# Value matmuls in pairs of steps and contexts through device memory in an attention stage

## The chip, the cores and the metric

The kernel runs on one NeuronCore of a Trainium2 chip. The metric is the device time of one execution in microseconds; three runs of the kernel before took 2110.3 to 2114.45 us, median 2111.44.

## What is computed

A two-layer tower over 4 sequences of 1024 tokens with 256 channels: embedding and layer norm, an RWKV mixer, a mixture of experts (two of eight), then a self-attention of 16 heads of 16 channels, and a second mixture of experts. The change touches the self-attention alone:

```python
def step(carry, kv):
    num, den = carry
    k_blk, v_blk = kv                                  # blocks of 256 keys
    s_blk = jnp.einsum('bhqd,bhkd->bhqk', q, k_blk) * scale
    m = jnp.max(s_blk, axis=-1, keepdims=True)         # of this block
    e = jnp.exp(s_blk - m)
    num = num + jnp.einsum('bhqk,bhkd->bhqd', e, v_blk)
    den = den + jnp.sum(e, axis=-1, keepdims=True)
...
return num / den
```

The result, times an output matrix, is added to the residual `h`. Each block of 256 keys is shifted by its own maximum, and the sums are added up without a correction.

## The kernel before

`attention` (line 1521) works through 16 groups, four heads of one sequence each. A group has 16 steps: two halves of 512 queries by eight tiles of 128 keys. All engines run the same order of groups, written out by hand with counting semaphores: group 0, a loop of four turns over three groups (`over_groups`), and three more.

Two pipelines share TensorE (PE). The first finds maxima a group ahead. `score` (L1688) multiplies 128 queries with 512 keys into one of three banks of PSUM (`at_pr`, `RING = 3`), and VectorE (DVE) takes two maxima per query from it (`largest`, L1815, called scans here). There are 64 of these units in a group, four in each step, 20 units ahead of the group being computed. GpSimd (POOL) splits the maxima into bf16 parts (`split_maxima`), PE turns them into rows (`turn_rows`, L1695), ScalarE (ACT) copies the rows (L1775), and SyncE (SP) places them by DMA under the queries. So a matmul with 108 rows gives scores less the maximum.

The second pipeline is that matmul: `key_scores` (L1702) gives, for four heads, 128 keys by 512 queries in four banks (`at_pk`); ACT takes the exponential of two heads at a time (`exps`, L1782) into `at_ex`, a buffer of two steps; and `values` (L1712) multiplies with the values, one head to each strip of 32 columns of the array, into one bank (`at_pv`). A column of ones beside the values gives the denominator. In a step PE issues score, two key matmuls, two scores, two key matmuls, one score, and then the values of the step before.

After eight steps the bank holds a half group of contexts, channels by queries. ACT copies it (`copy_ctx`, L1788), PE turns it in four pieces into a bank of the same ring (`turn_ctx`, L1720, at steps 2 and 10), and DVE takes the reciprocal of the denominators and multiplies (`divide`, L1823 and L1826) into `ctx_all`. The ring is one sequence of banks: scores, row turns (steps 1, 5, 9, 13) and context turns take them in turn, and each waits until the bank three places back has been read (`bank_free`).

`attention_out` (L1851) then gathers the contexts of a sequence on DVE (L1928), turns them on PE (L1887), copies them on ACT (L1918), multiplies them with the output matrix (L1898) and adds to `h` on DVE (L1939).

Of the kernel before, what the change touches and what calls it, by code (L numbers as in the profile page):

```python
# [1140 lines left out]
RING = 3  # L1141
VH = HD + 1
# [378 lines left out]
def attention(nc, st, qk_dram, in_k, rows_in, parts_out):  # L1521
# [3 lines left out]
    ctx_all, mx, qs, ks, vs, mp, stage, identb = (st[x] for x in ("ctx_all", "mx", "qs", "ks", "vs", "mp", "stage", "identb"))  # L1525
    with ExitStack() as ctx:
        sb, pb, sem = allocators(nc, ctx)
        ex = sb("at_ex", [P, 2 * GH * CHUNK], F32)
        raw = sb("at_raw", [P, CHUNK], F32)
        den = sb("at_den", [P, GH * GH], F32)  # L1530
# [18 lines left out]
        ctx_turned = sem("at_ctx_turned")  # L1549
        den_ready = sem("at_den_ready")  # L1550
        ctx_read = sem("at_ctx_read")
# [11 lines left out]
        for s in range(STEPS):  # L1563
            ORDER += [("S", A_STEP * s + k) for k in range(A_STEP)]
            if s == 2:
                ORDER.append(("C", 1))
            if s == 10:
                ORDER.append(("C", 0))
            if s in TURN_ROWS:
                ORDER.append(("T", TURN_ROWS[s]))  # L1570
# [33 lines left out]
        def _(sp):  # L1604
# [19 lines left out]
            for v in (NU - 1, NU):  # L1624
                for j in range(GH):
                    rows(LOOPS, v, j)

        @block.gpsimd
        def _(pool):
            pool.memset(zero[:, :], 0.0).then_inc(zero_set, 1)  # L1630
            pool.wait_ge(zero_set, 1)
            pool.sem_inc(split, GH)

            def splits(i, v):

                if is_first(i, v):
                    return
                for j in range(GH):
                    need(pool, maxed, i, v - 1, UNITS, (j + 1) * 2 * TB)
                    need(pool, rows_turned, i, v, GH, j + 1 - GH)  # L1640
                    need(pool, split, i, v, GH, j)
                    split_maxima(pool, zero[:, :], neg[:, :], rem[:, :], mx[:, j * TB * NB:(j + 1) * TB * NB],
                                 mp[:, j * TB * MROWS:(j + 1) * TB * MROWS], own, i * (4 * GH * NU) + 4 * (GH * (v - 1) + j), split)

            over_groups(pool, splits)

        @block.tensor
        def _(pe):
            pe.sem_inc(rows_turned, GH)

            def exists(i, v, item):
# [3 lines left out]
                if kind == "T":  # L1655
                    return not beyond(i, v + 1)
                return not (k == 1 and is_first(i, v))

            def read_out(i, v, item):
# [5 lines left out]
                elif kind == "T":  # L1665
                    need(pe, rows_copied, i, v + 1, GH, k + 1)
                else:
                    need(pe, ctx_read, i, v - k, 2, k + 1)
# [37 lines left out]
            def values(i, v, s):  # L1706
# [4 lines left out]
                for j in range(GH):  # L1711
                    last = pe.matmul(ps_v[32 * j:32 * j + 32, :], vs[u][:, kt * VT + j * VH:kt * VT + j * VH + 32],  # L1712
                                     ex[:, (s % 2) * GH * CHUNK + j * CHUNK:(s % 2) * GH * CHUNK + (j + 1) * CHUNK],
                                     start=(kt == 0), stop=(kt == TB - 1), skip_group_check=True)
                last.then_inc(pv_done, 1)

            def turn_ctx(i, v, half, r):
                need(pe, pv_copied, i, v, 2, half + 1)
                for t in range(CHUNK // P):
                    last = pe.transpose(ps_r[:, r * CHUNK + t * P:r * CHUNK + (t + 1) * P], raw[:, t * P:(t + 1) * P],  # L1720
                                        st["ident"][:, :])
                last.then_inc(ctx_turned, 1)
# [6 lines left out]
            def group(i, v):  # L1729
# [7 lines left out]
                for s in range(STEPS):  # L1737
# [24 lines left out]

            over_groups(pe, group)
            values(LOOPS, NU, STEPS - 1)
            pe.wait_ge(maxed, (GROUPS - 1) * UNITS)
            pe.wait_ge(rows_copied, GROUPS * GH)
            pe.wait_ge(ctx_read, 2 * GROUPS - 1)
            turn_ctx(LOOPS, NU, 1, bank(NU + 1, PLACE["C", 1]))

        @block.scalar  # L1770
        def _(act):
# [35 lines left out]
        def _(dve):  # L1807
# [10 lines left out]
            def divide(i, v, half, r):  # L1818

                need(dve, ctx_turned, i, v, 2, half + 1)  # L1820
                need(dve, ctx_read, i, v, 2, half)
                strips = ps_r[:, r * CHUNK:(r + 1) * CHUNK].rearrange("p (t j c) -> p (t j) c", j=GH, c=32)
                dve.reciprocal(den[:, :].unsqueeze(2), strips[:, :, HD:HD + 1]).then_inc(den_ready, 1)  # L1823
                need(dve, den_ready, i, v, 2, half + 1)
                at = i * (NU * TB * GCH) + (v * TB + half * TB // 2) * GCH
                dve.tensor_tensor(ctx_all[:, ds(at, CHUNK // P * GCH)].rearrange("p (t c) -> p t c", c=HD),  # L1826
                                  strips[:, :, 0:HD], den[:, :].unsqueeze(2).to_broadcast([P, GH * GH, HD]),
                                  ALU.mult).then_inc(ctx_read, 1)

# [3 lines left out]
            def group(i, v):  # L1833
                for s in range(STEPS):
# [3 lines left out]
                    if s == 2 and not is_first(i, v):  # L1838
                        divide(i, v - 1, 1, bank(v, PLACE["C", 1]))
                    if s == 10 and is_first(i, v):  # L1840
                        for k in range(2):
                            dve.wait_ge(parts_out[k], B * C * 32)
                    if s == 10:
                        divide(i, v, 0, bank(v, PLACE["C", 0]))

            over_groups(dve, group)
            divide(LOOPS, NU, 1, bank(NU + 1, PLACE["C", 1]))
            dve.wait_ge(ctx_read, 2 * GROUPS)

def attention_out(nc, st, wo):  # L1851

    h, ident, ctx_all = (st[x] for x in ("h", "ident", "ctx_all"))
    with ExitStack() as ctx:
        sb, pb, sem = allocators(nc, ctx)
        w_sb = sb("ao_w", [P, C * D], F32)
        stage = sb("ao_stage", [P, TB * D], F32)
        ct = sb("ao_ct", [P, 2 * C * S], F32)
        ps_t = pb("ao_pt", [P, 4 * CHUNK], F32)
        ps_o = pb("ao_po", [P, 2 * CHUNK], F32)  # L1860
        w_in = sem("ao_w_in")
        staged = sem("ao_staged")
        turned = sem("ao_turned")
        ct_ready = sem("ao_ct_ready")
# [3 lines left out]
        Q = C * NC  # L1868
        G = TB // 2

        def ct_of(b, c, lo, n):
            return ct[:, (b % 2 * C + c) * S + lo:(b % 2 * C + c) * S + lo + n]

        @block.sync
        def _(sp):
            sp.dma_start(w_sb[:, :].rearrange("p (c n) -> p c n", c=C), wo.rearrange("(c p) n -> p c n", p=P)).then_inc(w_in, 16)

        @block.tensor
        def _(pe):
            def turn(b):  # L1880
# [311 lines left out]
```

## Time and profile before

| | |
|---|---|
| median of three runs | 2111.44 us |
| the profiled execution | 2107.06 us, span 2105.3 us |
| mean granted clock of TensorE | 0.874 |
| PE busy | 1624.2 us (77%) |
| DVE busy | 1372.3 us (65%) |
| ACT busy | 956.5 us (45%) |
| POOL busy | 389.0 us (18%) |
| attention, first key matmul to last exponential | 961.2 to 1717.2 us |
| output projection, last add | 1770.45 us |

Busy times are sums over stages with different limits, so they don't say what bounds one stage. Matmuls are pipelined: the record of one lasts 0.38 us, and the next starts 0.22 us after it. The starts tell the pace, therefore, not the durations. "PEld" is the weight load, which runs beside PE.

### The profile page before, as it was taken

The page shows a single profiled execution, that of the slowest core. Times are in us where ns is not written, and L with a number is a line of the kernel's source. Part 1 is how long each engine was busy: PE and PEld are TensorE (multiplying, and loading weights), DVE is VectorE, ACT ScalarE, POOL GpSimd, SP SyncE. Part 2 cuts the span into 40 slices and gives each one's busy share as a digit, 9 for nine tenths or more (in the row PEclk, how much of TensorE's full clock was granted, in tenths as well). Part 3 has the DMA queues.
Part 4 walks back from the last instruction along what each step waited for, and adds up shares of the span by engine and source line. Part 5 has one row for each costly group of instructions (what it writes and reads, how often), then busy time and mean ns, then how long its engine had stood idle before and what let it go on. Part 6 is the DMA issues. An engine that isn't in the chain of part 4 may idle for free. (4 is left out here: it accounts for less than half of the span.)

```text
span 2105.3 us, 30869 instructions
## 1 busy us (share of the span) xinstructions
PE 1624.2 (77%) x8719; PEld 937.7 (45%) x8720; DVE 1372.3 (65%) x2714; ACT 956.5 (45%) x1218; POOL 389.0 (18%) x614
## 2 busy tenths in 40 slices
PE   0065543758999947779999999999999986628992
PEld 0033322757999933342332332332333236618992
DVE  5779988573444435868887887887888615473222
ACT  0145443103444423445776766776777761103440
POOL 7300000004555530001111111111111100003551
PEclk9977766658999977998999999999999998557996
DMA  3000000512222246550222332322222001501225
GB/s 113 20 0 0 0 0 0 185 55 79 70 70 71 68 127 175 115 130 7 39 38 39 50 53 38 48 39 39 38 38 38 3 6 41 200 0 43 71 70 177
DMA packets 82385, 126.09 MB, mean 60 GB/s; under 512 B 18868, under 2 KB 47284, under 8 KB 82100
## 3 DMA queue, kind: packets, MB, share of 16 engines
q1 hardware_dynamic: 67672, 82.61, 17.6%
q0 software_dynamic: 14592, 41.96, 6.6%
q8 instruction: 65, 1.06, 0.2%
q14 instruction: 56, 0.46, 0.1%
HBM read 78.65 MB, written 39.85 MB: 56 GB/s over the span
## 5 line engine op out<-in xcount | busy, mean ns | idle before, releaser
L1815 DVE TENSOR_REDUCE mx<-at_pr 128x2 f32<-128x512 f32 x960 | 606.5, 685 | 82.6 <-PE at_pr L1688 80.6
L1782 ACT ACTIVATE at_ex<-at_pk 128x1024 f32<-128x1024 f32 x512 | 499.5, 1021 | 205.9 <-PE at_pk L1702 203.4
L1688 PE MATMUL at_pr<-at_k,at_q 96*128 96x512 bf16 x960 | 338.8, 389 | 11.2 <-issue 6.8
L1702 PE MATMUL at_pk<-at_q,at_k 108*128 108x512 bf16 x1024 | 307.4, 382 | 5.4 <-issue 4.0
L1712 PE MATMUL at_pv<-at_ex,at_v 128*32 128x512 f32 x2048 | 275.3, 610 | 0.4 <-ACT at_ex L1782 0.4
L924 POOL DMA_INDIRECT x_xin<-xn,x_rows_now x112 | 108.7, 971 | 666.3 <-DVE x_rows_now L1002 633.7
L967 PE MATMUL x_ph<-x_xt,x_w_now 128*128 128x128 f32 x1792 | 221.6, 278 | 0.0
L967 PEld LDWEIGHTS x_ph<-x_xt,x_w_now 128*128 128x128 f32 x1792 | 212.5, 194 | 0.1
L976 PE MATMUL x_py<-l_w_sb,x_hidt 128*128 x896 | 211.8, 379 | 0.0
L1688 PEld LDWEIGHTS at_pr<-at_k,at_q 96*128 96x128 bf16 x960 | 95.2, 99 | 246.3 <-DVE mx L1815 135.6
L1055 ACT ACTIVATE x_w_now<-l_w_sb 128x1024 f32 x112 | 118.2, 1057 | 149.1 <-PEq L47 130.2
L976 PEld LDWEIGHTS x_py<-l_w_sb,x_hidt 128*128 128x128 f32 x896 | 161.8, 190 | 17.7 <-issue 0.4
L1702 PEld LDWEIGHTS at_pk<-at_q,at_k 108*128 108x128 bf16 x1024 | 97.5, 98 | 111.5 <-ACT at_ex L1782 19.8
L931 POOL DMA_INDIRECT y<-x_yout,x_rows_now x112 | 110.6, 988 | 177.2 <-DVE x_rows_now L1002 138.6
L1159 POOL TENSOR_TENSOR at_neg<-at_zero,mx 128x32 f32<-128x32 f32 x60 | 15.1, 252 | 612.1 <-DVE mx L1815 612.1
L359 PE MATMUL rw_pp<-rw_mix,rw_w 128*128 128x512 f32 x192 | 92.8, 643 | 27.7 <-DVE rw_mix L455 23.2
L1065 ACT ACTIVATE x_hidt<-x_hid 128x512 f32<-128x512 f32 x72 | 45.4, 630 | 145.2 <-DVE x_hid L1014 145.2
L346 PE MATMUL rw_pt<-ident,rw_xn 128*128 128x128 f32 x64 | 15.2, 427 | 117.1 <-ACT rw_xn L398 117.1
L1014 DVE TENSOR_TENSOR x_hid<-x_ph,x_b 128x512 f32<-128x512 f32 x72 | 49.8, 692 | 84.5 <-PE x_ph L967 84.5
L371 PE MATMUL rw_po<-rw_w,rw_out 128*128 128x256 f32 x128 | 38.9, 478 | 80.9 <-DVE rw_out L496 80.9
L1027 DVE COPY x_yout<-x_py 128x256 f32<-128x256 f32 x40 | 17.0, 424 | 113.9 <-PE x_py L976 113.9
L1712 PEld LDWEIGHTS at_pv<-at_ex,at_v 128*32 128x32 f32 x2048 | 40.5, 108 | 106.6 <-issue 97.2
(259 smaller groups left out, 1966.5 us busy)
## 6 DMA issues: line engine op xcount, KB each, us to landing
l_w_sb<-in_L_ffn_W SPq DMA_DIRECT2D x32, 512.0 KB, 9.8
qk_groups<-qk_parts SPq DMA_DIRECT2D x32, 384.0 KB, 4.6
at_q<-qk_groups SPq DMA_DIRECT2D x96, 128.0 KB, 4.2
at_k<-qk_groups SPq DMA_DIRECT2D x96, 128.0 KB, 6.6
xn<-g_xn SPq DMA_DIRECT2D x8, 1024.0 KB, 4.4
c_y<-y POOLq DMA_DIRECT2D x16, 512.0 KB, 5.3
at_v<-v_all SPq DMA_DIRECT2D x16, 272.0 KB, 8.0
c_y<-y SPq DMA_DIRECT2D x4, 1024.0 KB, 9.8
```

What stands on the lines that cost most here:

```text
L359: last = pe.matmul(ps_p[:, (k % 2) * CHUNK:(k % 2 + 1) * CHUNK], weight(i, c, d * P, P), mixed(i, c, m * CHUNK, CHUNK), start=(c == 0), st ...
L924: pool.indirect_dma_start(out=slot(xin, c, X4, D), out_offset=None, in_=xn_dram, in_offset=bass.IndirectOffsetOnAxis(ap=rows_now[:, 2 * (c ...
L931: pool.indirect_dma_start(out=y_dram, out_offset=bass.IndirectOffsetOnAxis(ap=rows_now[:, 2 * (c % X8) + 1:2 * (c % X8) + 2], axis=0), in_ ...
L967: last = pe.matmul(ps_h[:, (c % 2) * HID + m * P:(c % 2) * HID + (m + 1) * P], w1_now[:, at:at + P], xt[:, (c % 2) * D + k * P:(c % 2) * D ...
L976: last = pe.matmul(ps_y[:, (c % 2) * CHUNK:(c % 2) * CHUNK + D], hidt[:, (c % 2) * HID + k * P:(c % 2) * HID + (k + 1) * P], w2_sb[:, ds(e ...
L1014: dve.tensor_tensor(by(slot(hid, c, 2, HID)), by(slot(ps_h, c, 2, HID)), b1_all[:, ds(e * HC, HC)].unsqueeze(2).to_broadcast([P, HC, P]), ...
L1055: act.activation(slot(w1_now, c, 2, C * HID), w1_sb[:, ds(e * (C * HID), C * HID)], ACT.Copy).then_inc(w1_ready, 1)
L1688: pe.matmul(ps_r[:, r * CHUNK:(r + 1) * CHUNK], qs[u][0:QROWS, j * S + t * P:j * S + (t + 1) * P], ks[u][0:QROWS, j * S + half * CHUNK:j * ...
L1702: last = pe.matmul(ps_k[:, j * CHUNK:(j + 1) * CHUNK], ks[u][:, j * S + kt * P:j * S + (kt + 1) * P], qs[u][:, j * S + half * CHUNK:j * S ...
L1712: last = pe.matmul(ps_v[32 * j:32 * j + 32, :], vs[u][:, kt * VT + j * VH:kt * VT + j * VH + 32], ex[:, (s % 2) * GH * CHUNK + j * CHUNK:( ...
L1782: act.activation(ex[:, at:at + 2 * CHUNK], ps_k[:, pair * 2 * CHUNK:(pair + 1) * 2 * CHUNK], ACT.Exp).then_inc(exp_done, 1)
L1815: dve.tensor_reduce(mx[:, to:to + 2], ps_r[:, r * CHUNK:(r + 1) * CHUNK] .rearrange("p (k c) -> p k c", c=KEYS), AX_X, ALU.max).then_inc(m ...
```

## The change

It does three things. First, `values` is called on even steps only, for the two steps before, and `at_ex` holds four steps (`EX = 4`) in place of two. Second, the context turn and the division leave the loop: ACT copies a half group into one of two halves of `at_raw` (one step later than before), and POOL stores it by DMA to `contexts` in device memory, channel by channel. Third, `attention_out` loads contexts that lie there as the projection needs them, with no gather, turn or copy: denominators of a sequence are loaded as 128 x 128, inverted, stored, and loaded again spread over the 16 channels of each head; DVE multiplies, and PE projects out of four banks in place of two. Those of the first three sequences, and the load of the first, are put at the end of `attention`; the last one's are in `attention_out`.

```diff
+EX = 4
@@ attention, PE
-                    if s > 0:
+                    if s % 2 == 0 and s > 0:
+                        values(i, v, s - 2)
                         values(i, v, s - 1)
-                    elif not is_first(i, v):
+                    elif s == 0 and not is_first(i, v):
+                        values(i, v - 1, STEPS - 2)
                         values(i, v - 1, STEPS - 1)
-                    for item in (("C", 1),) if s == 2 else (("C", 0),) if s == 10 else ():
-                        bank_free(i, v, item)
-                        if exists(i, v, item):
-                            turn_ctx(i, v - item[1], item[1], bank(v, PLACE[item]))
@@ attention, ACT
-                need(act, pv_done, i, v, STEPS, s - 1)
-                at = (s % 2) * GH * CHUNK + pair * 2 * CHUNK
+                need(act, pv_done, i, v, STEPS, s + 1 - EX)
+                at = (s % EX) * GH * CHUNK + pair * 2 * CHUNK
...
-                need(act, ctx_turned, i, v, 2, half)
-                act.activation(raw[:, :], ps_v[:, :], ACT.Copy).then_inc(pv_copied, 1)
+                need(act, ctx_out[half], i, v, 16, 0)
+                act.activation(raw[:, half * CHUNK:(half + 1) * CHUNK], ps_v[:, :], ACT.Copy).then_inc(pv_copied, 1)
...
-                    if s == 0 and not is_first(i, v):
+                    if s == 1 and not is_first(i, v):
                         copy_ctx(i, v - 1, 1)
-                    if s == TB:
+                    if s == TB + 1:
                         copy_ctx(i, v, 0)
@@ attention, POOL
+            def store(i, v, half):
+                need(pool, pv_copied, i, v, 2, half + 1)
+                to = ctx_dram[ds(i * (NU * GH) + v * GH, GH)].rearrange("j r s -> (j r) s")
+                pool.dma_start(to[:, half * CHUNK:(half + 1) * CHUNK], raw[:, half * CHUNK:(half + 1) * CHUNK]).then_inc(ctx_out[half], 16)
...
+                    if j == 1 and not is_first(i, v):
+                        store(i, v - 1, 1)
+                    if j == GH - 1:
+                        store(i, v, 0)
@@ attention, DVE: divide() and its calls at s == 2 and s == 10 are gone
@@ new, called on SP
+def load_denominators(sp, st, ctx_dram, b, arrived):
+    sp.dma_start(st["dens"][:, b * P:(b + 1) * P], ctx_dram[b * HEADS:(b + 1) * HEADS, HD, :]).then_inc(arrived, 16)
+def store_reciprocals(sp, st, rden_dram, b, stored):
+    sp.dma_start(rden_dram[b * HEADS:(b + 1) * HEADS, :].rearrange("h (a q) -> (h a) q", q=P),
+                 st["dens"][:, b * P:(b + 1) * P]).then_inc(stored, 16)
+def load_contexts(sp, ct, rb, ctx_dram, rden_dram, b, arrived):
+    for c in range(C):
+        lo = b * HEADS + c * (HEADS // C)
+        sp.dma_start(ct[:, c * S:(c + 1) * S], ctx_dram[lo:lo + HEADS // C, 0:HD, :]).then_inc(arrived, 16)
+        sp.dma_start(rb[:, c * S:(c + 1) * S],
+                     rden_dram[lo:lo + HEADS // C, :].unsqueeze(1).to_broadcast([HEADS // C, HD, S])).then_inc(arrived, 16)
@@ attention_out, SP
+            for half in range(2):
+                sp.wait_ge(ctx_out[half], GROUPS * 16)
+            load_denominators(sp, st, ctx_dram, LAST, den_in)
+            load_contexts(sp, ct1, rb1, ctx_dram, rden_dram, 1, out_in[1])
+            sp.wait_ge(inverted, 1)
+            store_reciprocals(sp, st, rden_dram, LAST, rden_out)
+            sp.wait_ge(rden_out, B * 16)
+            for b in range(2, B):
+                sp.wait_ge(out_ready, (b - 1) * G)
+                load_contexts(sp, ct[b % 2], rb[b % 2], ctx_dram, rden_dram, b, out_in[b % 2])
@@ attention_out, DVE
+            def divide(b):
+                dve.wait_ge(out_in[b % 2], (b // 2 + 1) * 2 * C * 16)
+                t = ct[b % 2]
+                dve.tensor_tensor(t[:, :], t[:, :], rb[b % 2][:, :], ALU.mult).then_inc(divided, 1)
+            divide(0)
+            dve.wait_ge(den_in, (B + 1) * 16)
+            lo = LAST * P
+            dve.reciprocal(den[:, lo:lo + P], den[:, lo:lo + P]).then_inc(inverted, 1)
             for b in range(B):
                 if b < B - 1:
-                    gather(b + 1)
+                    divide(b + 1)
```

PE, two steps of the attention, the second with a row turn behind it. Before (the scores are L1688, the key matmuls L1702, the values L1712, the row turn L1695):

```order
L1688 MATMUL at_pr<-at_k,at_q 128x512
L1702 MATMUL at_pk<-at_q,at_k 128x512 x2
L1688 MATMUL at_pr<-at_k,at_q 128x512 x2
L1702 MATMUL at_pk<-at_q,at_k 128x512 x2
L1688 MATMUL at_pr<-at_k,at_q 128x512
L1712 MATMUL at_pv<-at_ex,at_v 32x512 x4
L1695 MATMUL at_pr<-at_identb,at_mp 96x128
L1688 MATMUL at_pr<-at_k,at_q 128x512
L1702 MATMUL at_pk<-at_q,at_k 128x512 x2
```

The same place of the changed kernel (scores L1718, key matmuls L1732, values L1742, row turn L1725), from a value block to the next:

```order
L1742 MATMUL at_pv<-at_ex,at_v 32x512 x8
L1718 MATMUL at_pr<-at_k,at_q 128x512
L1732 MATMUL at_pk<-at_q,at_k 128x512 x2
L1718 MATMUL at_pr<-at_k,at_q 128x512 x2
L1732 MATMUL at_pk<-at_q,at_k 128x512 x2
L1718 MATMUL at_pr<-at_k,at_q 128x512
L1725 MATMUL at_pr<-at_identb,at_mp 96x128
L1718 MATMUL at_pr<-at_k,at_q 128x512
L1732 MATMUL at_pk<-at_q,at_k 128x512 x2
L1718 MATMUL at_pr<-at_k,at_q 128x512 x2
L1732 MATMUL at_pk<-at_q,at_k 128x512 x2
L1718 MATMUL at_pr<-at_k,at_q 128x512
```

The value matmuls of the odd step have moved behind those of the even one; the row turn now stands between two runs of scores, with no value matmuls ahead of it.

SP, from the last stage of attention on, of the changed kernel (L1524 loads denominators, L1529 stores reciprocals, L1537 and L1538 load contexts and spread reciprocals; the two branches are the change of stage):

```order
L1524 DMA dens<-contexts 128x1x128 x3
L1529 DMA reciprocals<-dens 128x128 x3
L1537 DMA ct<-contexts 128x1x1024
L1538 DMA rb<-reciprocals 128x1x1024
L1537 DMA ct<-contexts 128x1x1024
L1538 DMA rb<-reciprocals 128x1x1024
L1547 UNCONDITIONAL_BRANCH
L1869 UNCONDITIONAL_BRANCH
L1524 DMA dens<-contexts 128x1x128
L1537 DMA ao_ct<-contexts 128x1x1024
L1538 DMA ao_rb<-reciprocals 128x1x1024
```

None of these stood there before; SP had one load of the output matrix, now ahead of them.

## Rows read from the trace of the kernel before

**Rows 1.** Busy us by engine, PE's clock and DMA in one stretch of attention.

```profile
1200.00:1248.00 48.00, 47.90 (x277) 15.26 (x274) 42.23 (x70) 33.51 (x39) 6.58 (x22) 1.00 0.29 42
```

**Rows 2.** Timeline of one step: start us, us, engine, line, tiles, count, [idle before].

```profile
1199.43 0.61 PE L1712 MATMUL at_pv<-at_ex,at_v 128*32 128x512 f32 x4
...
1199.97 0.39 PE L1688 MATMUL at_pr<-at_k,at_q 96*128 96x512 bf16 x1
...
1200.40 2.54 DVE L1815 TENSOR_REDUCE mx<-at_pr 128x2 f32<-128x512 f32 x4 [0.30 <-PE at_pr L1688]
...
1201.50 0.38 PE L1688 MATMUL at_pr<-at_k,at_q 96*128 96x512 bf16 x1
...
1201.81 1.07 PE L1712 MATMUL at_pv<-at_ex,at_v 128*32 128x512 f32 x8
...
1202.81 0.39 PE L1688 MATMUL at_pr<-at_k,at_q 96*128 96x512 bf16 x1
```

**Rows 3.** Timeline ahead of the first group, where scores and scans run alone.

```profile
949.88 3.08 DVE L1815 TENSOR_REDUCE mx<-at_pr 128x2 f32<-128x512 f32 x5 [5.73 <-PE at_pr L1688]
...
951.22 0.10 PEld L1688 LDWEIGHTS at_pr<-at_k,at_q 96*128 96x128 bf16 x1 [0.49 <-DVE mx L1815]
```

**Rows 4.** Timeline: context copy, row turn and copy, context turn; then a group later.

```profile
1203.75 1.94 ACT L1782 ACTIVATE at_ex<-at_pk 128x1024 f32<-128x1024 f32 x2 [0.90 <-PE at_pk L1702]
...
1205.86 0.60 ACT L1788 ACTIVATE at_raw<-at_pv 128x512 f32<-128x512 f32 x1 [0.17 <-PE at_pv L1712]
...
1208.48 0.26 PE L1695 MATMUL at_pr<-at_identb,at_mp 128*96 128x128 bf16 x1
...
1208.57 0.38 PE L1688 MATMUL at_pr<-at_k,at_q 96*128 96x512 bf16 x1
...
1208.85 0.27 ACT L1775 ACTIVATE at_stage<-at_pr 96x128 bf16<-96x128 bf16 x1 [0.41 <-PE at_pr L1695]
...
1211.40 0.65 PE L1720 MATMUL at_pr<-ident,at_raw 128*128 128x128 f32 x4
...
1250.87 1.02 ACT L1782 ACTIVATE at_ex<-at_pk 128x1024 f32<-128x1024 f32 x1 [0.90 <-PE at_pk L1702]
```

**Rows 5.** Timeline of two steps of the last group, without scores.

```profile
1690.71 1.04 PE L1702 MATMUL at_pk<-at_q,at_k 108*128 108x512 bf16 x4
...
1691.35 3.90 ACT L1782 ACTIVATE at_ex<-at_pk 128x1024 f32<-128x1024 f32 x4 [0.51 <-PE at_pk L1702]
...
1692.67 1.28 PE L1702 MATMUL at_pk<-at_q,at_k 108*128 108x512 bf16 x4
...
1694.88 0.39 PE L1702 MATMUL at_pk<-at_q,at_k 108*128 108x512 bf16 x1
```

**Rows 6.** Timeline from the last value matmuls to the last add of the projection.

```profile
1717.31 1.06 PE L1712 MATMUL at_pv<-at_ex,at_v 128*32 128x512 f32 x8 [0.36 <-ACT at_ex L1782]
...
1718.44 0.60 ACT L1788 ACTIVATE at_raw<-at_pv 128x512 f32<-128x512 f32 x1 [1.19 <-PE at_pv L1712]
...
1721.55 0.41 SPq L1876 DMA_DIRECT2D ao_w<-in_L_attn_w_o  x1
...
1721.60 1.43 DVE L1928 COPY ao_stage<-ctx_all 128x512 f32<-128x512 f32 x4 [1.03 <-PEq L47]
...
1731.77 7.37 PE L1898 MATMUL ao_po<-ao_w,ao_ct 128*128 128x256 f32 x32
...
1769.76 0.69 DVE L1939 TENSOR_TENSOR h<-h,ao_po 128x512 f32<-128x512 f32 x1 [1.04 <-PE ao_po L1898]
```

**Rows 7.** Transfers: POOL's issue, its landing, and DMA in two stretches (as rows 1).

```profile
L1296 POOL DMA_DIRECT2D c_y<-y x16: 748/750/806, 763.1 to 839.5; - x16
...
c_y<-y POOLq DMA_DIRECT2D x16, 512.0 KB, 5.3
...
775.00:780.00 5.00, 0.00 (x0) 0.00 (x0) 4.79 (x17) 0.20 (x1) 1.50 (x2) 0.50 0.67 212
...
1815.00:1820.00 5.00, 5.00 (x25) 5.00 (x25) 0.00 (x0) 0.00 (x0) 0.00 (x0) 0.50 1.07 365
```

More of the change, by code:

```diff
@@ L1626, in _ @@
                     rows(LOOPS, v, j)
+            sp.dma_start(st["wo_sb"][:, :].rearrange("p (c n) -> p c n", c=C), wo.rearrange("(c p) n -> p c n", p=P)).then_inc(den_in, 16)
+            for half in range(2):
+                sp.wait_ge(ctx_out[half], (B - 1) * (GROUPS // B) * 16)
+            for b in range(B - 1):
+                load_denominators(sp, st, ctx_dram, b, den_in)
+            sp.wait_ge(inverted, B - 1)
+            for b in range(B - 1):
+                store_reciprocals(sp, st, rden_dram, b, rden_out)
+            sp.wait_ge(rden_out, (B - 1) * 16)
+            load_contexts(sp, st["ct0"], st["rb0"], ctx_dram, rden_dram, 0, out_in[0])
         @block.gpsimd
@@ L1763, in _ @@
             over_groups(pe, group)
+            values(LOOPS, NU, STEPS - 2)
             values(LOOPS, NU, STEPS - 1)
[L1765 to L1768, printed above, removed]
         @block.scalar
@@ L1837, in group, with attention_out @@
                             largest(i, v, k, PLACE["S", k])
[L1838 to L1844, printed above, removed]
-            over_groups(dve, group)
[L1847 to L1853, printed above, removed]
+            over_groups(dve, group)
+            dve.wait_ge(den_in, B * 16)
+            for b in range(B - 1):
+                lo = b * P
+                dve.reciprocal(st["dens"][:, lo:lo + P], st["dens"][:, lo:lo + P]).then_inc(inverted, 1)
+def attention_out(nc, st, ctx_dram, rden_dram, ctx_out, den_in, rden_out, out_in):
+    h, ct0, rb0, den, w_sb = (st[x] for x in ("h", "ct0", "rb0", "dens", "wo_sb"))
     with ExitStack() as ctx:
         sb, pb, sem = allocators(nc, ctx)
[L1856 to L1864, printed above, removed]
+        ct1 = sb("ao_ct", [P, C * S], F32)
+        rb1 = sb("ao_rb", [P, C * S], F32)
+        ps_o = pb("ao_po", [P, 4 * CHUNK], F32)
+        inverted = sem("ao_inverted")
+        divided = sem("ao_divided")
         out_ready = sem("ao_out_ready")
@@ L1905, in _ @@
             for b in range(B):
                 if b < B - 1:
-                    turn(b + 1)
-                project(b)
-        @block.scalar
-        def _(act):
-            for b in range(B):
-                if b >= 2:
-                    act.wait_ge(out_ready, (b - 1) * G)
-                for q in range(Q):
-                    c, half = q // NC, q % NC
-                    act.wait_ge(turned, b * Q + q + 1)
-                    act.activation(ct_of(b, c, half * CHUNK, CHUNK), ps_t[:, q * CHUNK:(q + 1) * CHUNK],
-                                   ACT.Copy).then_inc(ct_ready, 1)
@@ L1921, in _ @@
-        @block.vector
-        def _(dve):
-            def gather(b):
-                need(dve, turned, b * Q)
-                for k in range(GROUPS // B):
-                    at = (b * (GROUPS // B) + k) * TB * GCH
-                    last = dve.tensor_copy(stage[:, :].rearrange("p (n g c) -> p n g c", g=GROUPS // B, c=GCH)[:, :, k, :],
-                                           ctx_all[:, at:at + TB * GCH].rearrange("p (n c) -> p n c", c=GCH))
-                last.then_inc(staged, 1)
-            gather(0)
-            for b in range(B):
-                if b < B - 1:
-                    gather(b + 1)
+                    divide(b + 1)
@@ L2088, in tower @@
     y1 = nc.dram_tensor("y1", [T + TILES1 * P, D], F32).ap()
+    ctx_dram = nc.dram_tensor("contexts", [B * HEADS, 32, S], F32).ap()
+    rden_dram = nc.dram_tensor("reciprocals", [B * HEADS, S], F32).ap()
     qk_dram = nc.dram_tensor("qk_groups", [GROUPS, 2, PARTS, GCH, S], BF16).ap()
```

104 lines of the change are left out of this document (35 added, 69 removed).

## The prediction

> **What bounds the kernel now.** The page's first two parts put the attention stage at 961 to 1718 us of a 2105.3 us span; the change touches this stage and the output projection behind it (to 1770 us), nothing else. I read first the busy times of a stretch of that stage, then the timeline of single steps, because a share of busy time does not say which wait ends last.
>
> In the stretch [rows 1] PE is busy 47.90 of 48 us at granted clock 1.00, the upper of its two levels (2.4 GHz), DVE 42.23 and ACT 33.51. One step [rows 2] starts with a score at 1199.97 and the next at 1202.81: 2.84 us. Eight score and key matmuls go out 0.22 us apart (1199.97 to 1201.50 for seven gaps), the value matmuls follow the last score after 0.31 and hold PE for 1.00 until the next score. Their second half starts 0.54 before that score (1199.43), so the first half takes 0.46. DVE starts the first scan 0.43 after its score and idles 0.30 per step, waiting for PE. So today PE sets the pace, and the value matmuls cost two changeovers per step: about 0.09 going in (0.31 against 0.22) and 0.54 against 0.46 or less going out.
>
> DVE is a close second. Fed without a break, it starts a scan every (3.08 - 0.68) / 4 = 0.60 us, and a score that waits for a bank starts 0.06 after the scan that frees it (949.88 + 0.60 + 0.68 = 951.16, then 951.22) [rows 3]. Four scans are 2.40 of 2.84 us, and only three banks lie between the two engines.
>
> **Part 1, pairs of value matmuls, while there are scores.** By the orders above, PE now issues eight scores and eight key matmuls, then the eight value matmuls of two steps (two records of each in the trace). Two value blocks together: 3 x 0.46 + 0.54 = 1.92 instead of 2.00, and one entry of 0.09 less: PE gains 0.17 per pair if nothing else waits. But something else waits. Walk the pair from its first score at 0, with the banks empty, score k+3 needing scan k:
> - Scans start at 0.43, 1.07, 1.67, 2.27, 2.87 (score + 0.43, or previous + 0.60) and end 0.68 later: 1.11, 1.75, 2.35, 2.95, 3.55.
> - Score 5 would go at 1.75, goes at 1.81. Score 6 at 2.46. Score 7 is due at 2.68 and needs scan 4: 3.01. Two key matmuls, score 8 at 3.67, values at 3.98, and 1.92 more: the pair lasts 5.90 against 5.68 today, **+0.22**. DVE, meanwhile, runs dry during the 1.92 us block and cannot make it up.
> - Four pairs of the eight in a group also hold a turn of row maxima, which takes a bank of the ring. Today it costs 0.09 (1208.48 to 1208.57) [rows 4]. Now the ring moves on by one: score 5 needs scan 3 (2.41), score 6 scan 4 (3.06), score 7 the turn's copy, score 8 at 3.93: 6.16 against 5.77, **+0.39**. In two of these four the ACT copy of the contexts (0.60) stands between the exponentials and the turn's 0.27 copy [rows 4]: the exponentials start at about 0.9 and 1.9, and if each copy waited for the end before it, they would end near 3.7, score 7 go at 3.75 and the pair last 6.6. ACT starts an instruction a little before the last one has ended (pitch 0.96 for 1.02 us, [rows 5]), so between 6.16 and 6.6 I take 6.4, **+0.6**.
>
> Gone in exchange are the context turn on PE, reciprocal and product on DVE, twice a group. A group lasts 1250.87 - 1203.75 = 47.12 us [rows 4]; less 16 x 2.84 and 4 x 0.09 this leaves 1.32 for both. Per group: 4 x 0.22 + 2 x 0.39 + 2 x 0.6 - 1.32 = +1.54. Scores are issued through 14 groups and 11 of the next 16 steps, 14.7 groups: **+23 us**.
>
> Kept at nothing: the store of the contexts by POOL (0.75 of its time, [rows 7]) twice a group, in front of a split of maxima that is not due for two steps; POOL is busy 6.58 of 48 us [rows 1]. If POOL came late, the turn behind it would. The four buffers of exponentials only remove waits: a buffer is reused after its values, two steps on. The loop's three back edges, with their refetch, stay. Three denominator loads, their reciprocals and the first context load stand on SP and DVE behind the last scores, beside the last group's 36 us.
>
> **Part 2, the last 21 steps, without scores.** There two steps take 1694.88 - 1690.71 = 4.17 us [rows 5] and ACT is nearly full: four exponentials in 3.90, pitch (3.90 - 1.02) / 3 = 0.96. In a pair both blocks' 1.92 come in one piece, while only two pairs of key banks are there to feed ACT. From the first key matmul at 0: exponentials at 0.64 (as from 1690.71 to 1691.35) and 1.60, ended at 1.66 and 2.62; the second step's key pairs wait for them (1.72 and 2.68), values at 2.68 + 0.22 + 0.31 = 3.21, end 5.13. That is +0.96 for 10.5 pairs, +10.1; two context turns less (1.32) and ACT's context copies, which now hold up exponentials (0.60 each), cancel: **+10**.
>
> **Part 3, the projection.** Today the last value matmuls end at 1717.31 + 1.06 = 1718.37 and the last add at 1770.45: 52.1 us, of it four projections (7.37 for the first, 7 taken for the later ones) and in between gathers, turns and copies [rows 6]. Now, from the end of the values as 0: copy to 0.7, POOL's store until 1.5, change of stage 1.03, so DVE and PE begin at 2.5. Batch 0 is loaded; its product over 128x2048 is an estimate of 2.5 (four times the 0.69 of an add over 512 columns would be 2.8). PE will have been idle until then, and a granted clock of 0.50, the lower level, does occur in busy stretches [rows 7]; at it the projection would take twice as long, so I give the first one 8.5: 5 to 13.5. The store lands about 3.5 after its issue (512 KB on that queue took 5.3), 4.3. SP then issues five loads at 0.41 each, and 2.1 MB take 5.7 us at the 365 GB/s that the weight loads reach [rows 6, 7]: batch 1 is there at 13, its product ends at 15.5, PE waits for one add and projects from 16.2 to 23.1. The last reciprocals go out behind batch 1's transfer, in time for batch 2, which SP starts at 13.5 (its buffer is free) and which lands 8 later, 21.5; product to 24, projection 24.7 to 31.6. Batch 3 starts when batch 1 is projected, 23.1, lands at 31, product 33.5, projection 34.2 to 41.1, last add 41.8. **-10 us.** Bounds: nothing hidden but the projections, 39 (-13); loads at the 212 GB/s of the loads for the combination [rows 7], 10 us each, 49 (-3).
>
> The Trainium skill, "DMA: Bandwidth & Descriptors", section on the anatomy of one SWDGE DMA, fits 2.0 us plus the bytes at 436 GB/s. For the 256 KB store that is 2.6 where I take 3.5 from the row, and the stage would end 0.9 us earlier. The trace does not agree for 512 KB, 5.3 against 3.2, so the row stands.
>
> **Sum.** 23 + 10 - 10 = **+23**. The profiled execution took 2107.06 us (span 2105.3), which gives 2130; it lies 4.4 below the median of 2111.44, and against that the forecast is **2134**. What the trace does not show is how long two value blocks take in one piece. From below, four halves at twice the 0.22 of a score matmul give 1.76, 0.16 less in each of 127 pairs or 20 us; from above two whole blocks, 2.00, 10 us more. I take 1.92, since a second block should start as the second half of one does.
>
> **Rivals.**
> - *Faster: PE stays the pacer.* Were the ring of banks no limit, each of 127 pairs would gain 0.17 to 0.24, the context turns their 1.32 a group, the projection its 10: 22 + 21 + 10 = -53, 2058 against the median. It decides by whether scan 4 is done when score 7 is due, at 2.68; that needs scans 0.49 apart, and the row says 0.60. The Trainium skill, "TensorEngine Tiling (Array Packing)", section Tiling Modes, says that changing the tiling mode drains TensorE; by that rule alone the change is a gain. The trace agrees with the rule: 0.31 into and 0.54 out of the value matmuls [rows 2]. It is the cover, DVE's three banks, that I hold against it. Chance 0.11.
> - *No change.* Value blocks at 1.76 and the projection at its best: 23 - 20 - 3 = 0. Chance 0.10.
> - *Slower still: the round trip eats the projection's gain*, with loads at 212 GB/s or the store late: 2141 to 2152. For it: nothing else but transfers paces batches 1 to 3. Against: the weight loads held 365 GB/s, and the row with 212 is one of loads that waited for DVE in between. Chance 0.14.
> - *It does not do what it says:* excluded by the orders above for the pairs; the turns are gone.
>
> My own case, slower by 4 to 30 us (2116 to 2141), has 0.65. About 0.2%, 4.2 us, can be told from no change. So faster 0.11, same 0.10, slower 0.79. The range from 2109 to 2152 takes in both bounds of the value blocks and of the loads, and leaves out the faster rival.
>
> **What would show it.** In the profile after: a group of 48 to 49 us instead of 47.12; scans of DVE in rows of eight with one idle of 0.8 to 1.1 us instead of two of 0.30; the score at place 7 of a pair starting about 3.0 after the first, released by DVE; pairs of about 5.1 in the last 21 steps; from the last values to the last add about 42. Groups under 46 us, or PE without a wait for DVE in a pair, would make the prediction wrong; a tail over 50 would make part 3 wrong.

## The result, and the profile after

The changed kernel takes **2133.0 us** (median of four runs, 2131.7 to 2137.24), the kernel before in the same comparison 2110.88 (2110.3 to 2114.45): a ratio of 1.0105, with a 95% interval of 1.0086 to 1.0123. The forecast was 2134, slower. The total agrees; its parts do not all agree. The profiled execution has a span of 2131.8 us against 2105.3, and its 26.5 us more divide so:

| stage | before | after | difference | predicted |
|---|---|---|---|---|
| start to first key matmul (code unchanged) | 961.2 | 963.7 | +2.6 | 0 |
| groups while there are scores, without back edges | 692.3 | 712.1 | +19.8 | +23 |
| the loop's three back edges, over a usual group | 17.4 | 11.9 | -5.5 | 0 |
| last 21 steps | 47.5 | 53.7 | +6.2 | +10 |
| end of the values to last add | 52.07 | 59.71 | **+7.6** | **-10** |
| behind the last add (code unchanged) | 334.8 | 330.6 | -4.2 | 0 |

The stretch behind the last add has two lengths in the eleven profiles of this document: 330.2 to 330.6 us in four of them and 334.3 to 334.9 in seven, without a change to its code. So its -4.2 is not shown to be the work of the change.

The busy times of the stretch of [rows 1], in the changed kernel (same columns):

```profile
1200.00:1248.00 48.00, 46.14 (x260) 15.05 (x256) 39.11 (x65) 32.40 (x39) 7.19 (x22) 1.00 0.28 53
```

PE was busy 47.90 of 48 us and has idle time now, at the same granted clock 1.00; DVE does less too (39.11 for 42.23). Neither is full, so they wait for each other. The timeline of one plain pair, which answers to [rows 2], says where:

```profile
1267.99 0.39 PE L1718 MATMUL at_pr<-at_k,at_q 96*128 96x512 bf16 x1
...
1268.42 4.93 DVE L1833 TENSOR_REDUCE mx<-at_pr 128x2 f32<-128x512 f32 x8 [1.45 <-PE at_pr L1718]
...
1271.02 0.39 PE L1718 MATMUL at_pr<-at_k,at_q 96*128 96x512 bf16 x1 [0.15 <-DVE mx L1833]
...
1271.68 0.38 PE L1718 MATMUL at_pr<-at_k,at_q 96*128 96x512 bf16 x1
1271.98 1.92 PE L1742 MATMUL at_pv<-at_ex,at_v 128*32 128x512 f32 x16
...
1273.84 0.39 PE L1718 MATMUL at_pr<-at_k,at_q 96*128 96x512 bf16 x1
```

Score 7 goes 3.03 us after the first, released by a scan, score 8 at 3.69, the values at 3.99, and the pair ends at 5.85, where two steps before took 5.68. The eight scans stand in one row, and DVE is idle 1.45 ahead of it. The next pair has a row turn, and its row of scans starts after 0.92; it lasts 6.12. The pair with row turn and context copy follows one later:

```profile
1285.81 0.39 PE L1718 MATMUL at_pr<-at_k,at_q 96*128 96x512 bf16 x1
...
1288.57 0.60 ACT L1806 ACTIVATE at_raw<-at_pv 128x512 f32<-128x512 f32 x1
...
1289.05 0.28 ACT L1793 ACTIVATE at_stage<-at_pr 96x128 bf16<-96x128 bf16 x1
...
1290.36 1.92 PE L1742 MATMUL at_pv<-at_ex,at_v 128*32 128x512 f32 x16
...
1292.21 0.39 PE L1718 MATMUL at_pr<-at_k,at_q 96*128 96x512 bf16 x1
```

The row copy stands behind the context copy on ACT, the values go 4.55 after the first score instead of 3.99, and the pair lasts 6.40 (two of the expectations below take 6.33 for it). The pairs of half a group, 5.85, 6.12, 5.85 and 6.40, add up to 24.2; a group takes 48.47 instead of 47.12 (exponentials of two groups start at 1210.13 and 1258.60, as in [rows 4]).

Two steps without scores, as in [rows 5]:

```profile
1727.71 1.04 PE L1732 MATMUL at_pk<-at_q,at_k 108*128 108x512 bf16 x4
1728.35 3.77 ACT L1800 ACTIVATE at_ex<-at_pk 128x1024 f32<-128x1024 f32 x4 [0.81 <-PE at_pk L1732]
...
1730.88 1.92 PE L1742 MATMUL at_pv<-at_ex,at_v 128*32 128x512 f32 x16
...
1732.74 1.04 PE L1732 MATMUL at_pk<-at_q,at_k 108*128 108x512 bf16 x4
```

They take 5.03 instead of 4.17, and ACT, which was idle for 4.17 - 3.90 = 0.27 of them, is now idle for 5.03 - 3.77 = 1.26. Last the projection, which answers to [rows 6]:

```profile
1740.40 1.06 PE L1742 MATMUL at_pv<-at_ex,at_v 128*32 128x512 f32 x8 [0.60 <-ACT at_ex L1800]
1741.53 0.60 ACT L1806 ACTIVATE at_raw<-at_pv 128x512 f32<-128x512 f32 x1 [1.19 <-PE at_pv L1742]
1742.42 0.54 POOL L1662 DMA_DIRECT2D contexts<-at_raw  x1 [15.87 <-ACT at_raw L1806]
1746.85 2.29 DVE L1901 TENSOR_TENSOR ct<-ct,rb 128x2048 f32<-128x2048 f32 x1 [44.30 <-PEq L47]
...
1747.85 0.61 SPq L1537 DMA_DIRECT2D ao_ct<-contexts  x1
...
1749.20 9.90 PE L1891 MATMUL ao_po<-wo_sb,ct 128*128 128x256 f32 x32 [7.73 <-DVE ct L1901]
...
1762.81 2.29 DVE L1901 TENSOR_TENSOR ao_ct<-ao_ct,ao_rb 128x2048 f32<-128x2048 f32 x1 [11.95 <-DMA ao_rb<-reciprocals]
1762.99 0.63 SPq L1537 DMA_DIRECT2D ct<-contexts  x1
...
1765.85 10.09 PE L1891 MATMUL ao_po<-wo_sb,ao_ct 128*128 128x256 f32 x32 [6.75 <-DVE h L1913]
...
1778.18 2.29 DVE L1901 TENSOR_TENSOR ct<-ct,rb 128x2048 f32<-128x2048 f32 x1 [10.69 <-DMA rb<-reciprocals]
...
1790.26 2.29 DVE L1901 TENSOR_TENSOR ao_ct<-ao_ct,ao_rb 128x2048 f32<-128x2048 f32 x1 [7.40 <-DMA ao_rb<-reciprocals]
...
1793.30 7.14 PE L1891 MATMUL ao_po<-wo_sb,ao_ct 128*128 128x256 f32 x32 [2.84 <-DVE h L1913]
```

Each of the three later products ends a wait for DMA. From the first load's issue to the product it takes 1762.81 - 1747.85 = 15.0 us for batch 1 and 1778.18 - 1762.99 = 15.2 for batch 2, where the prediction had about 8. Two stretches in the columns of [rows 1]:

```profile
1748.00:1757.00 9.00, 7.80 (x24) 6.45 (x25) 2.09 (x2) 0.00 (x0) 0.00 (x0) 0.63 0.49 142
...
1763.00:1776.00 13.00, 10.09 (x32) 8.11 (x32) 4.49 (x5) 0.00 (x0) 0.00 (x0) 0.66 0.46 149
```

Hardly anything but the loads moves there, at 142 and 149 GB/s, with the DMA engines busy about half of the time. The granted clock of 0.63 and 0.66 is a mean: it is at the lower level first (0.50 from 1747 to 1752, and from 1765.8 to 1770) and at the upper later (1.00 from 1757 to 1759.2). So the first two projections last 9.90 and 10.09 us, where the last one, at 1.00, lasts 7.14.

### The profile page after: what moved, and what is told of

Same layout as the page of the kernel before. It is cut to its first block and busy times, and to the rows that moved or that the text cites. A ratio compares the mean times of both kernels' runs of the same rounds, so it can differ in the third digit from the quotient of the medians.

```text
span 2131.8 us, 30410 instructions
## 1 busy us (share of the span) xinstructions
PE 1596.0 (75%) x8527; PEld 924.1 (43%) x8528; DVE 1345.8 (63%) x2642; ACT 935.6 (44%) x1202; POOL 407.0 (19%) x646
## 5 line engine op out<-in xcount | busy, mean ns | idle before, releaser
L1833 DVE TENSOR_REDUCE mx<-at_pr 128x2 f32<-128x512 f32 x960 | 592.9, 683 | 146.6 <-PE at_pr L1718 146.4
L1718 PE MATMUL at_pr<-at_k,at_q 96*128 96x512 bf16 x960 | 343.6, 388 | 39.3 <-DVE mx L1833 23.7
L1732 PE MATMUL at_pk<-at_q,at_k 108*128 108x512 bf16 x1024 | 305.0, 380 | 10.1 <-ACT at_ex L1800 9.7
L1742 PE MATMUL at_pv<-at_ex,at_v 128*32 128x512 f32 x2048 | 249.3, 604 | 0.6 <-ACT at_ex L1800 0.6
L1718 PEld LDWEIGHTS at_pr<-at_k,at_q 96*128 96x128 bf16 x960 | 91.6, 96 | 305.6 <-DVE mx L1833 202.4
L1732 PEld LDWEIGHTS at_pk<-at_q,at_k 108*128 108x128 bf16 x1024 | 95.4, 98 | 97.1 <-ACT at_ex L1800 26.9
L1742 PEld LDWEIGHTS at_pv<-at_ex,at_v 128*32 128x32 f32 x2048 | 54.1, 109 | 125.9 <-issue 94.1
L346 PE MATMUL rw_pt<-ident,rw_xn 128*128 128x128 f32 x64 | 15.2, 427 | 117.2 <-ACT rw_xn L398 117.2
```

The costliest lines, as they stand in the source:

```text
L1718: pe.matmul(ps_r[:, r * CHUNK:(r + 1) * CHUNK], qs[u][0:QROWS, j * S + t * P:j * S + (t + 1) * P], ks[u][0:QROWS, j * S + half * CHUNK:j * ...
L1732: last = pe.matmul(ps_k[:, j * CHUNK:(j + 1) * CHUNK], ks[u][:, j * S + kt * P:j * S + (kt + 1) * P], qs[u][:, j * S + half * CHUNK:j * S ...
L1833: dve.tensor_reduce(mx[:, to:to + 2], ps_r[:, r * CHUNK:(r + 1) * CHUNK] .rearrange("p (k c) -> p k c", c=KEYS), AX_X, ALU.max).then_inc(m ...
```

## The experiments

Theory A is the prediction's: the ring of three banks makes pairs dearer than single steps. Theory B: pairs cost little, and the way through memory brought the loss.
**Values in every step again, the rest of the change kept.**

```diff
-                    if s % 2 == 0 and s > 0:
-                        values(i, v, s - 2)
+                    if s > 0:
                         values(i, v, s - 1)
```

> The changed kernel with the value matmuls of each step issued in the next step again, and the context copies one step earlier, as before the change; contexts still go through memory. Theory (three banks between PE and DVE make the pair wait): a group goes from 48.44 us to 16 x 2.84 + 4 x 0.09 = 45.8, the last 21 steps lose 0.9 per pair, about 9 in all, and the time is 2133 - 14.7 x 2.6 - 9 = 2086 (2080 to 2092). Rival (the pairs are no loss; the stores to memory or the longer chain of ACT slow the loop): groups stay at 48 and the time at 2125 to 2135, or it rises, if pairs save changeovers.

The context copies also go back to their place one step earlier; the four buffers of exponentials stay. It takes 2091.05 us (2087.28 to 2095.46), ratio 0.9909 to the kernel before [0.989, 0.9928]. The pairs cost 2133.0 - 2091.05 = 42 us. In the two profiles attention alone, from the first key matmul to the end of the values, is 48.7 shorter for it, while the projection (2.0) and the unchanged code behind it (3.7) took longer. In the same stretch PE is full:

```profile
1200.00:1248.00 48.00, 48.00 (x276) 14.69 (x271) 42.51 (x68) 34.88 (x41) 7.19 (x22) 1.00 0.31 63
```

A group takes 45.71: 1.41 less than before, which fits the two context turns (1.32 in the prediction). Attention falls from 757.2 to 729.1, but the projection still takes 61.7. Theory B falls.

**Pairs alone, without the way through memory:** the kernel before with `EX = 4`, paired `values`, and `copy_ctx` a step later.

> The kernel before with only the first part of the change: value matmuls in pairs, four steps of exponentials, the copy of the contexts one step later; context turns, division and the projection as before. Theory (pairs cost, leaving out the turns pays): with the pairs of 5.85, 6.11 and 6.33 us that the changed kernel shows against 5.68 and 5.77, a group grows by about 2.5 us to 49.6, the last 21 steps by 9 us, and the time is 2111 + 36 + 9 = 2156 (2145 to 2162). Rival (the pairs are harmless, and it was the way through memory that slowed the loop): 2111 or less.

2162.68 (2161.3 to 2166.12), ratio 1.0248 [1.0231, 1.0266], just above the expected 2145 to 2162; a group 50.27 (49.6 expected), the projection 50.0. So pairs alone cost 51 us and the way through memory alone gives 20. Together they would be +31; the change has +22, as pairs cost 42 and not 51 where the context turns are gone. A group shows the same: pairs add 50.27 - 47.12 = 3.15 to it with the turns in the ring and 48.47 - 45.71 = 2.76 without, 5.7 us in 14.7 groups. That the turns' bank in the ring makes this difference is likely, but no run shows it.

**Shorter scans, in pairs and in the kernel before.** Each scan leaves out the second half of its blocks of keys, so the maxima, and with them the results, are others; only the times are of use. DVE then needs 0.42 for a scan.

```diff
+    .rearrange("p (k c) -> p k c", c=KEYS)[:, :, 0:KEYS // 2]
```

> The changed kernel; each scan in the attention stage reads only the first half of every block of keys, so the maxima are those of half the keys. A scan then takes about 0.35 us in place of 0.68. Theory (the fourth scan ends too late for the seventh score): the wait goes, a plain pair takes 16 x 0.22 + 0.09 + 1.92 = 5.5 us, a group 44 to 45, and the time falls to 2065 to 2080. Rival (PE itself is slower in pairs, or ACT is what holds it): a pair keeps 5.8 or more and the time stays above 2115.

> The kernel before with the same scans over half the keys. Theory (PE sets the pace there, scans are hidden): steps stay at 2.84, and only the turns of contexts gain, where scores wait for DVE: 0 to 8 us less than 2111. Rival (scans limit that kernel too): steps get shorter and the time falls by more than 20 us.

The changed kernel with it: 2117.25, the kernel before with it: 2104.82, one run each. The second confirms that PE sets the pace before: steps stay at 2.84 and a group at 47.12. The first is a miss: 16 us came back, not 53 to 68. Part of the miss lies outside attention: in the two profiles attention fell by 24.9 (from 777.7 to 752.8), but the projection, whose code is the same, took 69.0 instead of 59.7, as its three loads took 15.4, 18.5 and 22.1 there (13.8 to 15.4 in the five other profiles with these loads); why is open. In attention a plain pair fell to 5.54 as expected, but then the pairs met other limits:

```profile
1266.07 0.39 PE L1718 MATMUL at_pr<-at_k,at_q 96*128 96x512 bf16 x1
...
1268.08 0.11 PEld L1732 LDWEIGHTS at_pk<-at_q,at_k 108*128 108x128 bf16 x2 [0.36 <-ACT at_ex L1800]
...
1271.61 0.39 PE L1718 MATMUL at_pr<-at_k,at_q 96*128 96x512 bf16 x1
...
1274.85 0.28 ACT L1793 ACTIVATE at_stage<-at_pr 96x128 bf16<-96x128 bf16 x1
...
1275.19 0.39 PE L1718 MATMUL at_pr<-at_k,at_q 96*128 96x512 bf16 x1 [0.65 <-ACT at_stage L1793]
```

Key matmuls wait for exponentials to free a bank, and in a pair with turn and context copy a score waits for ACT's copy of the rows: that pair stays at 6.4 (the next one starts at 1278.02), and a group falls only to 46.65.

**ACT copies the rows ahead of the contexts**, once alone and once with the shorter scans: the call of `copy_rows` stands before those of `copy_ctx`.

> The changed kernel; where ACT has both to copy, it copies the row turn before the contexts. Theory (in two pairs of a group the seventh score waits for the bank of the row turn, which ACT reads only after 0.6 us of context copy): these pairs fall from 6.33 to about 6.11 us, a group from 48.44 to 48.0, the time by 6 us to 2127. Rival (scans set these pairs too): no change, 2133.

> As the run before, with scans over the first half of each block of keys. Theory (with short scans and the row copy first, PE and the key banks are all that is left): pairs with a turn at 5.7 to 5.8, a group at 45 to 45.5 in place of 46.65, and the time about 18 us under that of pairs with half scans, 2098 to 2104. Rival (a third wait holds pairs with a turn): a group stays above 46.3.

Alone: 2132.84 (2127.94 to 2139.61), ratio 1.0103 [1.0072, 1.0135]. The pairs with turn and copy fell from 6.40 to 6.12 and the group to 47.9, as expected. The total is a miss: 2127 was expected, and the median is that of the changed kernel. The profiled execution is 5.5 us shorter than the changed kernel's (2127.94 against 2133.42), though its back edges took 15.9 against 11.9, but two of the four runs took 2137.32 and 2139.61. So the gain is shown in the pairs and not in the total. With the shorter scans: 2094.39 in one run, below the expected 2098 to 2104 because the projection took 60.3 here and not 69.0; the group, 45.68, is just above the expected 45 to 45.5. With ring and row copy both relieved, pairs are as fast as the single steps of the first experiment (45.71) and no faster. Theory A holds with an addition: behind the ring stand two more limits, the row copy and the exponentials.

**Loads over all DMA engines**: the 16 channels of a head as outer dimension in place of the 8 heads, and the output matrix's rows in the same order.

```diff
-ctx_dram[lo:lo + HEADS // C, 0:HD, :]
+ctx_dram[lo:lo + HEADS // C, 0:HD, :].rearrange("h r s -> r h s")
```

> The changed kernel with contexts and reciprocals loaded so that the slowest dimension of the source has 16 rows (channel of the head) in place of 8 (head); the output matrix's rows are put in the same order. Theory (a load whose source has 8 outer rows runs on 8 of the 16 DMA engines): DMA share in the projection goes from 0.5 to about 1 and the wait for a batch from 13 us to 8, the time from the last values to the last add from 59.7 to about 47, the whole to 2121 (2116 to 2126). Rival (memory, or the repeated reads of one row, is the limit): share and time stay, 2133.

2134.85 (2131.05 to 2140.2), ratio 1.0114 [1.0093, 1.0135]: no gain in the total, a miss. The projection went from 59.7 to 56.5, not to 47. The transfers while batch 1 is loaded, first of the changed kernel (1747 to 1763), then of this one (1749 to 1762), as packets, MB and their time as a share of 16 engines:

```profile
q1 hardware_dynamic: 832, 2.23, 43.2%
```

```profile
q1 hardware_dynamic: 864, 2.23, 72.3%
```

A share of 43.2% in 16 us is 111 us of engine time, 72.3% in 13 us is 150. The same bytes are spread over more engines and cost them 36% more time (a 4 KB packet 280 ns instead of 169, medians of these two stretches). In the columns of [rows 1]:

```profile
1750.00:1761.00 11.00, 10.15 (x32) 8.11 (x32) 1.63 (x2) 0.00 (x0) 0.00 (x0) 0.69 0.86 204
```

The share is 0.86 where it was 0.49, the rate 204 GB/s where it was 142. Theory C is right about the engines and wrong about the price: from first issue to product it takes 12.1, 11.4 and 11.35 us instead of 15.0, 15.2 and 14.3. The last product starts 43.0 us after the values instead of 48.8, and of these 5.8 us the last projection gives 2.6 back: it waits 5.79 for its product and takes 9.78 at a mean granted clock of 0.73, where the changed kernel's took 7.14 at 1.00. The Trainium skill, "DMA: Bandwidth & Descriptors", section "Why a DMA increments its semaphore by 16 and not by 1", says that a transfer uses the largest number of engines up to 16 that divides the slowest dimensions of both its sides. The trace agrees (a share of 0.49 with 8 outer rows, 0.86 with 16); that half the engines would mean half the rate, which I had added for the expectation, it does not bear out.

**The last store by SP instead of POOL.**

```diff
-            store(LOOPS, NU, 1)
+            sp.wait_ge(pv_copied, 2 * GROUPS)
+            sp.dma_start(to[:, CHUNK:2 * CHUNK], raw[:, CHUNK:2 * CHUNK]).then_inc(rden_out, 16)
```

> The changed kernel with the very last store of contexts issued by SP in place of POOL. Theory (POOL, which has just issued a transfer, drains for 3.7 us at the end of the stage and holds all engines): the time from the copy of the last contexts to the first product goes from 4.7 us to about 1.5, and the last add comes 3 us sooner after the last values (56 to 57 in place of 59.7). Rival (the stage ends when the store has landed, whoever issues it): no change.

2137.22 in one run. In the changed kernel the trace has a DRAIN of POOL at the end of the stage, from 1742.40 for 3.68 us, and no engine starts the next stage before it ends. Here that drain falls beside attention:

```profile
1743.13 2.29 DVE L1904 TENSOR_TENSOR ct<-ct,rb 128x2048 f32<-128x2048 f32 x1 [39.41 <-PEq L47]
...
1759.79 2.29 DVE L1904 TENSOR_TENSOR ao_ct<-ao_ct,ao_rb 128x2048 f32<-128x2048 f32 x1 [12.57 <-DMA ao_rb<-reciprocals]
...
1776.79 9.84 PE L1894 MATMUL ao_po<-wo_sb,ct 128*128 128x256 f32 x32 [3.97 <-DVE h L1916]
...
1790.79 9.67 PE L1894 MATMUL ao_po<-wo_sb,ao_ct 128*128 128x256 f32 x32 [4.16 <-DVE h L1916]
```

The values end at 1741.16; product 0 comes 2.0 behind them instead of 5.4, product 1 18.6 instead of 21.4, product 3 46.6 instead of 48.8. Yet the last add comes after 60.0 instead of 59.7, where 56 to 57 was expected: the last projection takes 9.67 (granted clock 0.50 from 1790.8 to 1795), where the changed kernel's takes 7.14 at 1.00. The drain was real, and what was left of its gain, 2.2 us, was given back to the clock, in one profile of each kernel.

**All of it put right:** values in every step, two steps of exponentials, 16 outer rows, the last store on SP, a buffer of its own for each sequence, two sequences loaded beside the last group, the third by ACT's queue.

```diff
-EX = 4
+EX = 2
...
+            load_contexts(sp, st["ct1"], st["rb1"], ctx_dram, rden_dram, 1, out_in[1])
+        @block.scalar
+        def _(act):
+            act.wait_ge(rden_out, B * 16)
+            load_contexts(act, ct[2], rb[2], ctx_dram, rden_dram, 2, out_in[2])
```

> Unpaired value matmuls, two steps of exponentials as before the change, contexts through memory with the 16-row loads, the last store on SP, and each sequence in buffers of its own: the first two are loaded beside the last group, the third at the start of the projection by ACT's queue, the fourth as soon as its reciprocals are stored. Theory (the projection is a chain of loads, products and projections, 15 us per load): only the fourth load stays on the path, the time from the last values to the last add falls from 61.7 to 35 to 42, and the time to 2066 to 2074. Rival (the lower granted clock after idle time takes the gain back, or loads beside the last group slow it): above 2080.

**2066.9 us** (2065.11 to 2069.97), ratio 0.9789 [0.9774, 0.9804]: faster than both kernels, and as expected.

```profile
1693.37 1.06 PE L1746 MATMUL at_pv<-at_ex,at_v 128*32 128x512 f32 x8 [0.60 <-ACT at_ex L1801]
...
1698.76 15.91 PE L1895 MATMUL ao_po<-wo_sb,ct 128*128 128x256 f32 x64 [4.32 <-DVE ct L1905]
...
1714.51 7.07 PE L1895 MATMUL ao_po<-wo_sb,ao_ct 128*128 128x256 f32 x32
...
1720.89 2.29 DVE L1905 TENSOR_TENSOR ao_ct<-ao_ct,ao_rb 128x2048 f32<-128x2048 f32 x1 [5.50 <-DMA ao_rb<-reciprocals]
...
1723.93 7.15 PE L1895 MATMUL ao_po<-wo_sb,ao_ct 128*128 128x256 f32 x32 [2.35 <-DVE h L1917]
```

Three projections follow each other without a wait, only the last sequence's load still shows (5.50), and the projection ends 37.4 us after the values, against 61.7 with the values in every step alone. That difference, 24.3, matches the difference of the two times (24.2). The run changes the loads' form, their time, their buffers and the last store at once, and how the 24 us divide among them is not shown.

## Why the prediction came out as it did

- **What bounds the kernel before: right.** With scans of 0.42 it gains 6.2 us only, and its steps stay at 2.84.
- **Part 1, pairs while there are scores: right in mechanism, sizes a little high.** Score 7 waits for scan 4 until 3.03 (predicted 3.01), score 8 3.69 (3.67), values 3.99 (3.98). Two value blocks take 1.86 instead of the 1.92 chosen, since a block's half starts every 0.43 and not 0.46; so a plain pair has 5.85 (5.90), one with a turn 6.12 (6.16), one with turn and copy 6.40 (6.4, and there the row copy does wait behind the context copy on ACT). DVE's idle ahead of a row of scans is 0.92 to 1.45, and not 0.8 to 1.1 as I wrote. +19.8 against +23. That the loop's back edges stay was assumed at nothing; in the profiles they took 5.5 less, 11.9 for 17.4; with the rows copied first, nearly the same loop, they took 15.9. Over all profiles the three kernels with context turns in the loop have 16.4 to 17.4 and the eight without 11.2 to 15.9; so the change may have a part in it, but that is not shown.
- **Part 2, the last 21 steps: right in mechanism, too dear.** A pair takes 5.03 (5.13); 10.5 pairs by 0.86 are 9.0. The same 21 steps take 45.2 with the values in every step and 54.9 with pairs alone, against 53.7 in the changed kernel and 47.5 before: so pairs cost 53.7 - 45.2 = 8.5 there, or 54.9 - 47.5 = 7.4 where the turns stay (10.1 predicted), and leaving the context turns out gives 47.5 - 45.2 = 2.3, which the context copies were to cancel and did not.
- **Part 3, the projection: wrong, in sign.** The step that failed is "2.1 MB take 5.7 us at the 365 GB/s that the weight loads reach: batch 1 is there at 13". (These terms, a store landed at 4.3, five issues of 0.41 and the 5.7, come to 12.1; 13 has 0.9 without a name.) Its product starts 21.4 after the values: the first load is issued at 6.4 instead of 4.7, and it takes 15.0 instead of 8.3; batch 2's at 36.7 (predicted 21.5), batch 3's at 48.8 (31), the last add comes at 59.7 (41.8). Even the bound that I gave, 212 GB/s and 49 us, was too good: 142 to 149 GB/s. The weight loads were the wrong row to take it from, as they have another shape; with 16 outer rows these loads reach 190 to 204. The run with 16 outer rows shows that the engines used are one reason, worth 5.8 at the last product and, after a slower last projection, 3.2 us of the 59.7 - 41.8 = 17.9 missed; the drain of POOL, which the prediction did not have (its stage begins at 2.5, the trace's at 5.4), is another, 2.8 to 3.4 at its place; projections of 9.90, 10.09 and 9.24 us that start at a granted clock of 0.50, where I had given 8.5 to the first and 7 to the others, are the third. The two that were run alone gave little, 3.2 and nothing. The prediction's own sign against this part, a tail over 50, came true.
- **Why the total agrees: by luck.** 23 + 10 - 10 was to be +23; +19.8, -5.5, +6.2, +7.6 and -1.6 of unchanged code are 26.5 in the profiles. The projection's miss of 17.6 (+7.6 against -10) is offset by 3.2 in part 1, 3.8 in part 2, and 5.5 and 1.6 that the change does not explain. The medians differ by 22.1, 4.4 less than the two profiled executions.
- **The rivals.** PE did not stay the pacer; even with shorter scans and the row copy moved ahead, pairs only reach the single steps' pace. "No change" needed the value blocks at 1.76 and the projection at its best, and had neither. "Slower still" named the right mechanism, a round trip that eats the projection's gain, with a chance of 0.14; its time, 2141 to 2152, was not reached because pairs came out 7.0 cheaper than forecast, in parts 1 and 2, and the back edges and the unchanged code 7.1 shorter.

The prediction's 3.5 us for POOL's store of 256 KB was too long: the transfers' table of the changed kernel has

```profile
contexts<-at_raw POOLq DMA_DIRECT2D x32, 256.0 KB, 2.6
```

The Trainium skill, "DMA: Bandwidth & Descriptors", in its section on the anatomy of one SWDGE DMA, has the fit of the prediction, from which 2.6 is the estimate for this size; the trace agrees here, where for 512 KB it did not [rows 7].

## What to carry to other kernels

Before work is grouped to save changeovers, walk the group with the buffers that lie between the two engines: three banks and a scan of 0.60 us cannot cover a block of 1.9 us, and the saving of some 0.2 per pair turned into a loss of 42 us (in the profiles 8.5 us in the steps without scores, where two pairs of key banks had to cover that block). A transfer's rate is taken from a row of the same shape, with the same outer dimension and the same packets, not from the fastest one in the trace. And where a round trip through memory takes work off an engine, its loads are best issued while that engine is still busy with something else: the run that did so, together with 16 outer rows and the last store on SP, gained 24 us, where in the kernel with pairs the rows alone gained 3.2 in the projection and the store alone nothing.

## What the runs showed of the hardware

- A load whose outer dimension has 8 rows kept the DMA engines busy 0.49 of the time, 16 rows 0.86; but the median 4 KB packet then took 280 ns instead of 169, so a load took 19 to 25% less time and not half of it. What the packets wait for was not settled.
- POOL's DRAIN at the end of a stage, just after it had issued a store, lasted 3.68 us, while the store landed 2.3 after its issue. With the store on SP, POOL's drain (3.64, then after an earlier store) lay beside attention, and the stage changed 3.4 us sooner. In the last run, with loads beside it, POOL's last store took 8.2 to land and the drain 9.57. In all eight profiles with such stores the drain ended 1.3 to 1.4 us after POOL's last store had landed, which fits a wait for that store; SP's store of the same size, which landed after 2.0, did not hold the stage.
- A small store of reciprocals, queued behind four loads of 512 KB, landed 12.1 us after its issue; three of the same size in attention, without such loads ahead, landed after 1.6.
- The clock of projections that follow a wait: after 6.75 us of idle PE a projection took 10.09 (granted clock 0.50 in its first 4.2 us), after 2.84 one took 7.14 (1.00 throughout).
